# Context conversion in slices ahead of the norm's end, and the stream norm's small operations on GpSimd, in a two-layer decoder

## What was changed

`context_high` no longer runs in one piece at the start of `context_attention`. It is called with k = 0 to 3 from ScalarE's `normalise` for n = 1, one column chunk in each of the first four pieces of the norm that lies ahead of it; the semaphore c_ext is dropped, and the loads, TensorE's first score matmuls and GpSimd's subtractions wait for c_hi by chunk. `tokens_high` is cut into three parts, in three pieces. For n = 5 VectorE stops after the aggregate, and adding EPS and negating the mean are done by GpSimd in `rounds`. All AHEAD tables get new numbers, and STEPS, the counts of VectorE's self-waits, follow.

```diff
--- before.py
+++ after.py
@@ -121,7 +121,7 @@
 PARTS_FIRST = {0: (1, 1), 1: (1, 2), 3: (1, 5), 6: (2, 0)}
 PARTS_SECOND = {1: (1, 3), 2: (1, 4)}
 PART_BANK = [0, 4, 0, 4, 0, 4]
-STEPS = (61, 68, 170, 26, 17)
+STEPS = (61, 68, 168, 25, 16)
 SLOT = 32
 GROUPS = NH // 4
 LANES = P // SLOT
@@ -291,6 +291,8 @@
         front, cross = Side("_f"), Side("_x")
         carrier = sb("carrier", [P, 1])
         fixed = sb("fixed", [P, QT])
+        small = sb("small", [P, QT])
+        minus = sb("minus", [P, QT])
 
 
         qk_h = sb("qk_h", [P, 2, SEQ], F16)
@@ -400,7 +402,7 @@
         xt_ready = [count(f"xt_ready{n}") for n in range(6)]
         xs_ready = [count(f"xs_ready{n}") for n in range(7)]
         nv = [count(f"nv{n}") for n in range(7)]
-        nw = [count(f"nw{n}", 2) for n in range(7)]
+        nw = [count(f"nw{n}", 3 if n == 5 else 2) for n in range(7)]
 
         def both(name, per):
             return [count(f"{name}{i}", per) for i in range(2)]
@@ -435,10 +437,9 @@
         sa_nx = count("sa_nx")
         sa_w = count("sa_w")
 
-        c_hi = count("c_hi")
-        c_ext = count("c_ext")
+        c_hi = count("c_hi", len(CHUNKS))
         c_lo = count("c_lo")
-        tok_hi = count("tok_hi")
+        tok_hi = count("tok_hi", 3)
         tok_lo = count("tok_lo")
 
         def heads_(name, per):
@@ -542,20 +543,20 @@
         PIECES = [SA + QUOTIENTS + NORM, 17 + NORM, EC + 4 + ROUTING + EC // 4 + NORM, SA + QUOTIENTS + NORM, 2 * CUT * NPAIR, 2 + FFN + NORM,
                   2 * (XH - CUT) * NPAIR, 10, LOADING + 2 * XH + 4, 2 + NORM]
         AHEAD = [
-            {0: [0, 1, 0, 0, 0, 0, 0, 0, 0, 0, 0, 0, 0, 0, 0, 0, 1, 0, 0, 0, 0, 0, 0, 1, 1, 0, 1, 0, 0, 0, 0, 4, 0],
-             1: [0, 0, 0, 0, 0, 0, 3, 1, 0, 0, 0, 0, 0, 0, 1, 0, 1, 0, 0, 0, 0, 0, 0],
-             2: [0, 0, 0, 0, 0, 0, 0, 3, 1, 0, 0, 0, 1, 0, 0, 0, 0, 0, 0, 0, 0, 1, 0, 0, 0, 0, 0, 0, 1, 0, 3, 0, 0, 0, 2],
-             3: [0, 0, 0, 0, 0, 0, 0, 0, 0, 1, 0, 0, 0, 0, 0, 0, 1, 0, 2, 0, 0, 0, 0, 1, 0, 0, 0, 0, 0, 0, 0, 0, 0]},
-            {0: [0, 0, 0, 0, 1, 0, 0, 1, 1, 0, 2, 0, 1, 0, 1, 0, 0, 0, 2, 0, 4, 4, 1, 0, 2, 1, 1, 2, 0, 0, 0, 1, 0],
-             1: [0, 0, 3, 2, 1, 0, 0, 5, 3, 1, 2, 0, 1, 0, 0, 0, 1, 2, 0, 0, 3, 0, 0],
-             2: [2, 0, 0, 2, 5, 1, 3, 3, 2, 2, 2, 7, 1, 0, 0, 0, 1, 0, 0, 0, 3, 2, 0, 0, 0, 5, 1, 1, 1, 0, 0, 0, 0, 2, 1],
-             3: [4, 0, 1, 0, 0, 1, 0, 0, 2, 1, 0, 1, 0, 2, 2, 0, 2, 4, 1, 0, 2, 1, 0, 0, 4, 0, 2, 1, 0, 5, 0, 0, 0]},
-            {0: [0, 0, 0, 2, 2, 0, 2, 0, 2, 1, 2, 3, 2, 2, 1, 0, 1, 2, 0, 3, 3, 2, 1, 1, 5, 0, 1, 0, 0, 2, 0, 0, 1],
-             1: [2, 0, 4, 0, 1, 1, 1, 2, 4, 0, 0, 4, 0, 0, 0, 1, 3, 0, 2, 0, 1, 1, 0],
-             5: [0, 3, 0, 2, 1, 3, 2, 0, 0, 1],
-             2: [0, 3, 0, 0, 0, 3, 1, 3, 2, 1, 1, 2, 2, 0, 3, 0, 1, 0, 2, 0, 1, 2, 0, 2, 1, 0, 2, 0, 3, 2, 3, 2, 1, 2, 1],
-             3: [1, 0, 3, 0, 0, 0, 2, 0, 1, 2, 3, 1, 2, 0, 0, 4, 1, 1, 0, 0, 3, 1, 1, 2, 4, 0, 2, 2, 0, 2, 0, 0, 2]},
-            {5: [65, 6, 5, 11, 38, 0, 1, 0, 3, 33]},
+            {0: [1, 0, 0, 0, 0, 0, 0, 0, 0, 0, 0, 0, 0, 0, 1, 1, 0, 0, 0, 0, 0, 0, 0, 0, 0, 1, 0, 0, 2, 1, 0, 0, 0],
+             1: [0, 0, 5, 0, 0, 0, 0, 0, 3, 0, 0, 0, 0, 0, 0, 0, 0, 0, 0, 0, 0, 0, 0],
+             2: [0, 0, 0, 0, 0, 2, 0, 0, 0, 0, 0, 0, 1, 1, 0, 0, 0, 1, 0, 0, 1, 1, 0, 2, 0, 0, 0, 0, 0, 0, 2, 0, 0, 0, 0],
+             3: [0, 0, 0, 0, 0, 0, 2, 0, 0, 0, 0, 0, 0, 2, 0, 0, 0, 0, 1, 0, 0, 0, 0, 0, 0, 0, 0, 0, 0, 0, 0, 0, 1]},
+            {0: [0, 0, 0, 0, 1, 0, 0, 1, 1, 1, 2, 0, 0, 1, 1, 3, 0, 2, 0, 0, 3, 0, 4, 0, 3, 1, 0, 1, 0, 0, 0, 0, 4],
+             1: [0, 0, 0, 0, 1, 1, 3, 2, 4, 1, 2, 0, 0, 3, 0, 0, 0, 0, 1, 1, 0, 0, 2],
+             2: [4, 0, 0, 1, 1, 1, 5, 3, 7, 0, 0, 2, 0, 0, 1, 2, 1, 2, 0, 0, 2, 1, 2, 0, 0, 2, 0, 1, 1, 1, 4, 0, 0, 2, 0],
+             3: [0, 1, 0, 3, 0, 1, 0, 3, 1, 1, 1, 2, 0, 0, 1, 0, 1, 3, 0, 1, 0, 1, 0, 0, 4, 0, 5, 3, 0, 0, 4, 0, 2]},
+            {0: [0, 1, 1, 1, 1, 1, 0, 1, 2, 1, 2, 2, 2, 0, 2, 0, 1, 2, 0, 2, 3, 2, 4, 5, 2, 0, 4, 0, 0, 0, 1, 1, 2],
+             1: [1, 1, 2, 0, 1, 1, 2, 0, 3, 0, 2, 0, 0, 3, 2, 0, 0, 0, 0, 0, 0, 0, 4],
+             5: [1, 2, 1, 0, 2, 2, 0, 2, 0, 0],
+             2: [1, 0, 2, 3, 0, 3, 0, 3, 1, 2, 1, 1, 1, 1, 0, 2, 0, 2, 1, 0, 2, 4, 0, 1, 1, 1, 0, 3, 2, 2, 0, 3, 0, 0, 1],
+             3: [1, 1, 2, 1, 1, 0, 2, 0, 1, 1, 2, 3, 2, 3, 0, 2, 2, 0, 1, 0, 3, 1, 0, 1, 5, 2, 0, 2, 0, 4, 0, 1, 0]},
+            {5: [65, 5, 7, 9, 2, 1, 1, 8, 6, 62]},
         ]
         TOTAL = XH * NPAIR
 
@@ -575,7 +576,6 @@
             def load_context(b):
                 if not b.known(0):
                     sp.wait_ge(c_lo.sem, c_lo.at(b.plus(-1), 1))
-                    sp.wait_ge(c_ext.sem, c_ext.at(b.plus(-1), 1))
                 sp.dma_start(ct32[0:DC, :], d["ctxT"][at_(b)].rearrange("a c k -> (a c) k")).then_inc(ct_in.sem, 16)
                 sp.dma_start(mrow_u8[DC + 2:DC + 3, :], d["mask"][at_(b), :]).then_inc(ct_in.sem, 16)
 
@@ -840,10 +840,10 @@
                 pe.wait_ge(xt_ready[1].sem, xt_ready[1].at(b, 1))
                 mm(bank(6, KE, 0, SEQ), a_mat[:, 0, :], front.xt[:, 1:1 + SEQ], start=True, stop=True).then_inc(xa_q[0].sem, 1)
                 yield
-                pe.wait_ge(c_ext.sem, c_ext.at(b, 1))
-                pe.wait_ge(c_hi.sem, c_hi.at(b, 1))
                 pe.wait_ge(xa_ql[0].sem, xa_ql[0].at(b, 1))
                 for q in range(8):
+                    if q < len(CHUNKS):
+                        pe.wait_ge(c_hi.sem, c_hi.at(b, q + 1))
                     if q >= 3:
                         pe.wait_ge(xa_xd[0].sem, xa_xd[0].at(b, q - 2))
                     t, (k0, n) = q // 4, CHUNKS[q % 4]
@@ -1196,14 +1196,16 @@
             def normalise(b, n, side, res):
 
                 for piece in range(NORM - 1):
-                    if b.known(0) and n == 1 and piece == 0:
+                    if n == 1 and piece < len(CHUNKS):
+                        context_high(b, piece)
+                    if b.known(0) and n == 1 and piece == len(CHUNKS):
                         split_up(0)
                     if b.known(0) and n == 2 and piece == 0:
                         store_up(1)
                     yield
                 if n == 6:
                     act.wait_ge(x_out.sem, b.n * 16 + 16)
-                act.wait_ge(nw[n].sem, nw[n].at(b, 2))
+                act.wait_ge(nw[n].sem, nw[n].at(b, nw[n].per))
                 y = side.nri[:].bitcast(F32)
                 for t in range(QT):
                     m = fn(source[n][:, t, :], res[:, t, :], ACT.Identity, bias=side.nr[:, 1, t:t + 1], scale=y[:, t:t + 1])
@@ -1260,25 +1262,31 @@
                 yield
                 yield from normalise(b, 3 * i + 1, front, front.res[0])
 
-            def context_high(b):
+            def context_high(b, k):
 
                 c = contexts[b.odd]
-                if not b.known(0, 1):
-                    act.wait_ge(xa_s[1].sem, xa_s[1].at(b.plus(-2), TOTAL))
-                elif b.known(1):
-                    act.wait_ge(folded, 2 * XH + 3)
-                act.wait_ge(ct_in.sem, ct_in.at(b, 32))
-                fn(c.h[DC:KE, :], mrow_u8[DC:KE, :], ACT.Identity, bias=xcol[DC:KE, 1:2], scale=xcol[DC:KE, 0:1]).then_inc(c_ext.sem, 1)
-                nc.scalar.copy(c.h[0:DC, :], ct32[0:DC, :]).then_inc(c_hi.sem, 1)
-
-            def tokens_high(b):
+                cols = slice(CHUNKS[k][0], CHUNKS[k][0] + CHUNKS[k][1])
+                if k == 0:
+                    if not b.known(0, 1):
+                        act.wait_ge(xa_s[1].sem, xa_s[1].at(b.plus(-2), TOTAL))
+                    elif b.known(1):
+                        act.wait_ge(folded, 2 * XH + 3)
+                    act.wait_ge(ct_in.sem, ct_in.at(b, 32))
+                fn(c.h[DC:KE, cols], mrow_u8[DC:KE, cols], ACT.Identity, bias=xcol[DC:KE, 1:2], scale=xcol[DC:KE, 0:1])
+                nc.scalar.copy(c.h[0:DC, cols], ct32[0:DC, cols]).then_inc(c_hi.sem, 1)
+
+            def tokens_high(b, k):
 
                 c = contexts[b.odd]
-                act.wait_ge(tok_in.sem, tok_in.at(b, 32))
-                if not b.known(0, 1):
-                    act.wait_ge(xa_pv[1].sem, xa_pv[1].at(b.plus(-2), XH))
-                nc.scalar.copy(c.tok_h[:, 0:NK - 1, :], raw_tok[:, 0:NK - 1, :])
-                nc.scalar.copy(c.tok_h[0:LASTK, NK - 1, :], raw_tok[0:LASTK, NK - 1, :]).then_inc(tok_hi.sem, 1)
+                if k == 0:
+                    act.wait_ge(tok_in.sem, tok_in.at(b, 32))
+                    if not b.known(0, 1):
+                        act.wait_ge(xa_pv[1].sem, xa_pv[1].at(b.plus(-2), XH))
+                tiles_ = slice(4 * k, 4 * (k + 1))
+                m = nc.scalar.copy(c.tok_h[:, tiles_, :], raw_tok[:, tiles_, :])
+                if k == 2:
+                    m = nc.scalar.copy(c.tok_h[0:LASTK, NK - 1, :], raw_tok[0:LASTK, NK - 1, :])
+                m.then_inc(tok_hi.sem, 1)
 
             def row(b, i, h):
 
@@ -1321,13 +1329,12 @@
```

(29 more changed lines are left out.)

## The computation

```python
x = _layernorm(x + _L0_attn_ref(x, ...))                 # 16 heads, RoPE, causal
x = _layernorm(x + _L0_xattn_ref(x, ctx_768, ctx_768, ...))   # one head over 1601 context tokens
x = _layernorm(x + _L0_ffn_ref(x, ...))                  # routed experts, 8 of 32, and a shared one
x = _layernorm(x + _L1_attn_ref(x, ...))                 # 16 heads, relative positions, causal
x = _layernorm(x + _L1_xattn_ref(x, ctx_768, mask, ...)) # 12 heads over 1601 context tokens
x = _layernorm(x + _L1_ffn_ref(x, ...))                  # thresholded experts, linear
```

```python
def _layernorm(x, axis=-1, eps=1e-05):
    m = jnp.mean(x, axis=axis, keepdims=True)
    v = jnp.var(x, axis=axis, keepdims=True)
    return (x - m) / jnp.sqrt(v + eps)
```

## The kernel as it stood

| | |
|---|---|
| median time of three runs | 1867.55 us |
| profiled execution, its own time | 1870.49 us |
| its span | 1868.7 us |
| PE (TensorE matmul) busy | 1697.8 us, 91% |
| DVE (VectorE) busy | 1158.1 us, 62% |
| ACT (ScalarE) busy | 912.7 us, 49% |
| POOL (GpSimd) busy | 1003.0 us, 54% |
| chain that ended last | PE 72%, DVE 15%, ACT 8%, POOL 3%, issue 2% |

### One profiled run, no edit

One profiled execution on the slowest core, in us unless ns is written; L12 is line 12 of the kernel. 1 busy time (PEld: TensorE's weight loads), 2 busy tenths in 40 slices (PEclk: granted clock), 3 DMA queues, 4 the chain that ended last, 5 costly groups with the idle time before them and its releaser, 6 DMA issues.

```text
span 1868.7 us, 46700 instructions
## 1 busy us (share of the span) xinstructions
PE 1697.8 (91%) x19768; PEld 1341.1 (72%) x19768; DVE 1158.1 (62%) x3067; ACT 912.7 (49%) x1891; POOL 1003.0 (54%) x1088
## 2 busy tenths in 40 slices
PE   5787789899999999999999999999999998999996
PEld 2544477677786777777876877877777777868885
DVE  6355447755676657755676656756677556765653
ACT  2622354456454554456444565445544554545553
POOL 2502363368535684367735584366734686356664
PEclk6675799999999999999999999999999999999998
DMA  6100010000000010000100010000100000000000
GB/s 181 48 1 1 1 30 2 1 2 20 15 2 2 2 31 4 2 2 5 31 1 2 2 31 4 2 2 2 31 4 2 2 2 5 1 2 2 2 5 4
DMA packets 24101, 22.88 MB, mean 12 GB/s; under 512 B 16267, under 2 KB 22133, under 8 KB 23413
## 3 DMA queue, kind: packets, MB, share of 16 engines
q1 hardware_dynamic: 23892, 19.89, 3.9%
HBM read 18.83 MB, written 1.05 MB: 11 GB/s over the span
## 4 chain that ended last, share of the span: by engine, by line
PE 72%; DVE 15%; ACT 8%; POOL 3%; issue 2%; ACTq 0%; POOLq 0%; DVEq 0%
PE ps L941 6%; PE ps L943 6%; PE ps L908 6%; PE ps L942 6%; PE ps L959 5%; PE ps L960 5%; PE ps L961 5%; PE ps L1118 3%; DVE xmax_x L1818 3%; PE ps L981 2%; DVE smax L1740 2%; POOL pr_l L1456 2%; PE ps L782 2%; PE ps L775 1%; PE ps L745 1%
## 5 line engine op out<-in xcount | busy, mean ns | idle before, releaser
L1456 POOL TENSOR_TENSOR xp_l<-xp 128x512 f16<-128x512 f32 (+1 forms) x672 | 657.2, 982 | 612.7 <-ACT xp L1301 612.2
L1301 ACT ACTIVATE xp<-ps 128x512 f32<-128x512 f32 (+1 forms) x672 | 380.3, 566 | 494.5 <-PE ps L943 382.1
L1818 DVE TENSOR_REDUCE xmax_x<-ps 128x1 f32<-128x512 f32 x576 | 387.3, 685 | 179.5 <-PE ps L908 176.1
L1456 POOL TENSOR_TENSOR pr_l<-pr 128x512 f16<-128x512 f32 (+1 forms) x248 | 249.8, 1035 | 114.8 <-ACT pr L1253 114.0
L959 PE MATMUL ps<-c_tok,xp 128*128 128x97 f16 (+1 forms) x1248 | 193.2, 209 | 0.0
L961 PE MATMUL ps<-c_tok,xp_l 128*128 128x97 f16 (+1 forms) x1248 | 192.5, 208 | 0.0
L960 PE MATMUL ps<-c_tok,xp 128*128 128x97 f16 (+1 forms) x1248 | 192.4, 208 | 0.0
L959 PE MATMUL ps<-cx_tok,xp 128*128 128x97 f16 (+1 forms) x1248 | 191.7, 208 | 0.6 <-POOL xp_l L1456 0.6
L961 PE MATMUL ps<-cx_tok,xp_l 128*128 128x97 f16 (+1 forms) x1248 | 191.0, 207 | 0.0
L960 PE MATMUL ps<-cx_tok,xp 128*128 128x97 f16 (+1 forms) x1248 | 190.9, 207 | 0.0
L943 PE MATMUL ps<-xq_h,c_hl 96*128 96x256 f16 (+1 forms) x624 | 172.8, 277 | 0.0
(11 more groups left out here) (361 smaller groups left out, 4360.9 us busy)
## 6 DMA issues: line engine op xcount, KB each, us to landing
ct<-in_ctxT SPq DMA_DIRECT2D x8, 600.4 KB
raw_tok<-in_ctx SPq DMA_DIRECT2D x8, 576.0 KB
c_wg<-in_wg SPq DMA_DIRECT2D x1, 1088.0 KB, 7.4
c_wu<-in_wu SPq DMA_DIRECT2D x1, 1088.0 KB, 9.7
c_wd<-in_wd SPq DMA_DIRECT2D x1, 1088.0 KB, 4.9
xin<-in_x SPq DMA_DIRECT2D x8, 128.0 KB, 2.1
out<-ys SPq DMA_DIRECT2D x8, 128.0 KB, 1.9
c_wd<-in_sel SPq DMA_DIRECT2D x1, 768.0 KB
```

Source lines behind the costliest of these rows:

```text
L1301: fn(xp_slot(i, n)[0:k_, 0:w], bank(first_bank + n % 2, k_, 0, w), ACT.Exp, scale=scale).then_inc(xa_e[i].sem, 1)
L1456: sub = lambda out, a, b_: nc.gpsimd.tensor_tensor(out, a, b_, ALU.subtract)
L1818: red(cross.xmax[:, t, c:c + 1], bank(PART_BANK[q], P, 0, PARTS[c][1]), AX.X, ALU.max).then_inc(xa_xd[1].sem, 1)
```

## A guess before measuring

TensorE was taken to bound the kernel where the change acts, so only its pauses count: 14 + 7 = 21 us gross, about 15 us kept after part comes back. Likeliest 1852 us, range 1838 to 1864.

## Timing with the edit

Run time went up by 2.9%.

The changed kernel takes 1924.94 us (median of four, 1921.53 to 1925.68) against 1867.47 us before: ratio 1.0293, 95% interval 1.0268 to 1.0318. It is 57 us slower; 1852 us was forecast.

The account below looks back on a forecast made before the run.

Parts of the forecast that it names:

- list of things given back: Stream pieces' new places, first query ahead of its neighbours' data, more small instructions between exponentials: gain 21 us down to about 15.
- The first pause: After the norm, ScalarE's two context conversions (3.2 us) precede the query; TensorE idles about 1.7 us per batch, 14 over eight.
- the stream's full score banks: During the 3.2 us conversion no stream exponential leaves ScalarE, so the stream's two score banks stay full and TensorE pauses.
- in four slices between which exponentials can run: Conversion moved ahead of the norm's end in four slices, letting exponentials run between; meant to remove the first pause, 14 us.
- 1 us more per batch: Eight conversion instructions for two: perhaps 1 us more ScalarE time per batch, with slack at 49% busy.
- The second pause: Stream norm's EPS addition on VectorE (median 2,989 ns) stalls beside GpSimd; TensorE loses about 1 us per batch, 7 over seven.
- the price by counting matmuls: Second pause: TensorE starts 16 matmuls in 2 us instead of 35 two windows before, read as about 1 us lost per batch.
- The strongest way to the other side: Slices hold up exponentials or norm at self attention's end, new places feed stream badly: 3 us per batch, 1874 us.
- gross gain of 21 us: Sum of both pauses removed, 14 + 7 = 21 us, before part comes back.
- A chance of 0.08 for slower: Chances for the whole change: faster by over 0.2% 0.86, within 0.2% 0.06, slower 0.08.

## Review

### Why the prediction was wrong

Main cause: the new places of the stream's pieces (the cross attention's work, which fills the gaps of the other chain, the front). Put alone into the kernel before, they took it from 1869.83 to 1926.68 us (ratio 1.0295), the full loss of the change (1.0293). The step of the prediction that failed is the term for them: they stood in a list of things given back, 6 us for all of it, and which stages they emptied and filled was not read. They cost 57 us. The loss would not have gone without them, though: with all else of the change on the old places the kernel took 1917.39 us (ratio 1.0241), because the early conversion then costs 47.6 us by another way, told below.

- What the new places do. They take stream matmuls from the context attention, the last FFN and the experts, and put them into the two self attentions. With them alone, one batch in the middle of the run became 3.9 us longer. The context attention lost 31 matmuls and took 2.0 us longer (36.54 for 34.51 us), at a mean clock of 0.91 for 1.00: its own chain of small steps now leaves TensorE waiting, 15.3 us over the kernel for the negated maxima, a wait that was not there before, and 16.9 us for the query's low half, for 7.8. The last FFN, with 34 fewer, returned 1.1 us, and the experts, with 12 fewer, 2.1 us. In the self attentions TensorE was already dense (693 matmuls in 51.6 us). With 38 more the first one takes 2.8 us longer, and with the conversion slices in it as well 5.1 us; the second, with 40 more, takes 2.3 us longer, all at clock 1.00 but the one with the slices (0.99). In the first batches, with the new places only in their tables and in that of the run's end, the kernel came 15 us later to the third batch's context attention.
- The clock. With less of the stream to fill with, TensorE pauses, and in some batches its granted clock then falls from 1.00 to 0.50. In the changed kernel it does so at 535.9 us, after TensorE had started 5 matmuls in 2 us, and stays at 0.50 to 549.6 us; those experts take 65.95 us where the same 598 matmuls take 60.21 us at clock 1.00. It happened in three of the kernel's batches, and did not in others: behind the same pause at 978.6 us the clock stayed at 1.00. The records show only these two levels; the Trainium skill says the same, that the gate passes half of the pulses or all and nothing between (TensorE: Matmul & The Clock Gate, Part 1), and the trace agrees. About 70 us more of the run are spent at 0.50; at 5.7 us for a fall like this one, whose low stretch lasted some 14 us, this is up to half of the loss (70 x 5.7 / 14 = 29 us, an estimate). TensorE's busy time fits it: for the same 19768 matmuls it grew by 28.4 us, and the time in which TensorE runs nothing by 26.1 us.
- The first pause, TensorE idle at the first score matmuls behind the context conversion, priced at 14 us in all. That the conversion delays these matmuls was right: with all of the change these waits shrank from 14.9 to 3.2 us, with its other parts on the old places to 4.3 us, and with the new places in both kernels the context attention is 2.7 us shorter per batch. The way was not the one told, the stream's full score banks: in the 3 us that were read, TensorE stood 0.79 us for the front's own query and 0.91 us for VectorE's maxima of the front's scores. The step that failed is "in four slices between which exponentials can run", taken to mean that the slices cost nothing where they went. They lie on ScalarE ahead of the norm's scaling, for which the next sublayer waits. With the new places in both kernels, moving them saved TensorE 14.7 us of waits at the scores and cost it 15.1 us of waits for the norms' output (12.9 to 28.0 us). Over the whole kernel the other parts of the change, on the new places, are worth nothing (1.0293 with them, 1.0295 without).
- The slices' own cost was mis-sized. I took 1 us more per batch; a slice takes 0.72 + 0.53 us, four take 5.0 us, and the two long instructions took 3.25 us: 1.7 us more.
- A dependence was not seen. The conversion writes a buffer that the stream of two batches ago still reads. With everything of the change but on the old places ScalarE stood 18.3 us in six batches at the first slice (3.05 us in the one looked at) until that stream's last scores, and the stream's next query came behind the slices: TensorE's wait for it grew from 1.6 to 25.8 us, and the first attention took 58.0 us for 51.6. So neither half of the change could be had alone at a low price: early conversion on the old places waits for the stream, and the places that clear the stream away starve other stages. The two losses do not add up: 47.6 us and 56.9 us alone, 57.5 us together.
- The second pause, VectorE's 3 us stall at the stream norm's small operation, priced at 7 us. The stall was real (3.0 us in six batches and 0.9 us in a seventh) and went away, but without it the kernel took 1868.76 us for 1869.83 (ratio 0.9992, interval 0.9982 to 1.0001): 1.1 us, and no more than 3.4 us by the interval. The step that failed is the price by counting matmuls: 16 in 2 us against 35 two windows before compared different matmuls, since the number changes from window to window anyway (32, 24, 26 and 23 in four windows in a row of the kernel without the stall). TensorE was busy 1.90 of those 2.00 us, so 0.1 us could be gained there and not 1 us. Without the stall VectorE waited about as long for ScalarE and TensorE.
- That VectorE stood still because of GpSimd holds: the stalled operation began at 894.24 us and ended at 897.23 us, and GpSimd's unbroken subtractions ended at 897.20 us. All seven stalls ended within 0.03 us of the end of a GpSimd subtraction. The Trainium skill (SBUF — State Buffer, "SBUF: two separate sides") says that the two engines share a pair of ports which one of them holds for a whole instruction; the trace agrees, and shows a wait over several GpSimd instructions in a row.
- The strongest way to the other side was named with the right places (slices ahead of the norm, a badly fed stream), but priced at 3 us per batch: 1874 us. Its sum does not come out either: 8 x 3 = 24 us less the gross gain of 21 us is 3 us over, not 6. No gross gain showed in the time. A chance of 0.08 for slower was far too low for a change that replaces every number of the order of all engines.

What stays open: how the 57 us split between idle time and the lower clock beyond the estimate above, since no run changed the clock alone. The mean clock of an execution does not price it: of the kernel with the new places alone one execution had 0.946 and took 1928.04 us, the others 0.929 to 0.932 and took 1924.62 to 1927.18 us. Of the 54.5 us between the two profiled executions 27 lie ahead of the third batch's context attention, and these were followed less closely than the steady batches. Cutting the token conversion was not run alone.

### What to carry to other kernels

When a change rewrites the order of interleaved work, price the order first: count per stage what was taken out and put in. Here work added to a dense stage cost its full share of time (38 matmuls on 693, 2.8 us on 51.6), and work taken from a latency-bound stage returned little (34 matmuls for 1.1 us) or cost time (31 fewer, 2.0 us longer). Moving a blocking operation ahead of a wait only helps if nothing awaited lies behind it there; look for what its engine does next, and for who still reads its target buffer. A stalled engine is worth its stall only if the bottleneck waits for it, and windows of matmul counts compare only where they hold the same matmuls.

### What the runs showed of the hardware that was not expected

- A VectorE operation on 128x2 elements took 2,989 ns (median of eight) beside back-to-back GpSimd subtractions, and 168 to 170 ns as a rule in the front's norms. It waited out the rest of one GpSimd instruction and three more behind it (six times), and did not get in between them.
- Cutting ScalarE's conversion of 1601 columns into four cost more than expected: 1.72 to 4 x 0.72 us on 3 partitions, and 1.53 to 4 x 0.53 us on 96.
- A pause of TensorE and the low stretch behind it did not go together one to one. Behind pauses of 1.1 to 1.2 us the changed kernel has 13.7 us at 0.50 in three batches and nothing in three others; pauses of 1.9 us ahead of the context attention were followed by 3.4 us, 6.8 us or nothing, and the kernel before shows 3.4 us in most batches.
